# Sums over views and experts on TensorE, experts of the first tile moved into the loop over heads, last value product split

**Profiler page.** How to read it: one execution, slowest core, us unless ns; L and a number is a source line. 1 busy time by engine, 2 the same in 40 slices (tenths; PEclk the granted TensorE clock), 3 DMA queues, 4 the chain that set the end, 5 groups by cost and what they waited for, 6 DMA issues and landing times.

```text
span 121.7 us, 2933 instructions; the slowest of 8 cores (121.0 to 121.7 us)
## 1 busy us (share of the span) xinstructions
PE 107.8 (89%) x1080; PEld 62.1 (51%) x1080; DVE 61.7 (51%) x211; ACT 63.3 (52%) x140; POOL 42.9 (35%) x72
## 2 busy tenths in 40 slices
PE   6999999978978999999999899998999996989251
PEld 2334354434545467576564565665555784563140
DVE  0605691064553254633224638566434753689963
ACT  4102276487353558777555767557423645642720
POOL 8221920639722224224212232354323350112740
PEclk9999999999999999999999999999999999985955
DMA  3999974878988778888765799889770000000001
GB/s 119 218 308 254 286 298 159 245 227 232 315 264 267 192 228 227 279 256 250 213 196 185 222 239 322 220 267 298 224 199 25 5 0 0 3 0 5 0 0 43
DMA packets 12497, 22.19 MB, mean 182 GB/s; under 512 B 1217, under 2 KB 3777, under 8 KB 12354
## 3 DMA queue, kind: packets, MB, share of 16 engines
q1 hardware_dynamic: 12194, 21.55, 60.0%
q10 hardware_dynamic: 288, 0.44, 1.3%
HBM read 12.42 MB, written 9.57 MB: 181 GB/s over the span
## 4 chain that ended last, share of the span: by engine, by line
PE 74%; DVE 14%; issue 5%; ACT 5%; POOL 1%; DVEq 0%; ACTq 0%
PE ps L1057 16%; PE ps L1076 11%; PE ps L1090 7%; PE ps L1034 7%; PE ps L934 6%; PE ps L990 6%; PE ps L962 3%; PE ps L1004 3%; DVE s_sb L719 2%; PE ps L997 2%; ACT raw_sb L483 2%; PE ps L972 2%; PE ps L978 2%; DVE attn L912 1%; PE ps L1130 1%
## 5 line engine op out<-in xcount | busy, mean ns | idle before, releaser
L719 DVE CUSTOM_DVE_ANT_0 s_sb<-ps,bd 128x512 f32<-128x512 f32 x32 | 22.1, 690 | 34.8 <-PE ps L1057 34.8
L387 POOL TENSOR_SCALAR s_sb<-s_sb,s_max 128x512 f32<-128x512 f32 x32 | 22.3, 698 | 45.8 <-DVE s_max L719 45.8
L483 ACT ACTIVATE raw_sb<-ps 128x576 f32<-128x576 f32 x32 | 20.8, 651 | 18.3 <-PE ps L1034 17.4
L1057 PE MATMUL ps<-keys,qu 32*128 32x256 f32 x128 | 23.0, 423 | 4.2 <-DVE s_max L719 1.8
L1034 PE MATMUL ps<-rp,qv 32*128 32x288 f32 x128 | 24.3, 453 | 0.2 <-ACT raw_sb L483 0.2
L489 ACT ACTIVATE prob<-ps 128x512 f32<-128x512 f32 x32 | 18.9, 594 | 7.1 <-PE ps L1076 7.1
L1076 PE MATMUL ps<-wa,s_sb 128*128 128x128 f32 x128 | 20.7, 286 | 0.0
L1076 PEld LDWEIGHTS ps<-wa,s_sb 128*128 128x128 f32 x128 | 13.5, 140 | 11.1 <-issue 6.3
L1057 PEld LDWEIGHTS ps<-keys,qu 32*128 32x128 f32 x128 | 10.3, 183 | 12.4 <-issue 5.7
L1034 PEld LDWEIGHTS ps<-rp,qv 32*128 32x128 f32 x128 | 9.8, 183 | 2.7 <-issue 2.1
L1090 PE MATMUL ps<-prob,v_ext 128*32 128x128 f32 x256 | 8.6, 276 | 0.8 <-ACT prob L489 0.8
(11 more groups left out here) (136 smaller groups left out, 142.6 us busy)
## 6 DMA issues: line engine op xcount, KB each, us to landing
windows<-raw_sb SPq DMA_DIRECT2D x32, 288.0 KB, 3.7
bd<-windows SPq DMA_DIRECT2D x32, 256.0 KB, 4.8
wb<-pack_b SPq DMA_DIRECT2D x1, 1316.0 KB, 11.5
x<-x_all SPq DMA_DIRECT2D x4, 256.0 KB, 7.0
wi<-w_int SPq DMA_DIRECT2D x1, 576.0 KB, 11.5
wa<-pack_a SPq DMA_DIRECT2D x1, 392.0 KB, 5.7
wave<-waves ACTq DMA_DIRECT2D x1, 288.0 KB, 3.3
xo<-x_own SPq DMA_DIRECT2D x1, 192.0 KB, 3.1
```

The lines of the kernel that those rows point to most:

```text
L387: pool.tensor_scalar(s_sb[:, u % S_RING, :], s_sb[:, u % S_RING, :], -1.0, s_max[:, u % (2 * S_RING):u % (2 * S_RING) + 1], ALU.mult, ALU. ...
L483: act.activation(raw_room(u).rearrange("p (a n) -> p a n", a=2), RAW, ACT.Copy).then_inc(S["raw_out"], 1)
L719: dve.tensor_tensor_reduce(s_sb[:, u % S_RING, :].rearrange("p (f n) -> p f n", f=HALVES), SCORE, bd_room(u).rearrange("p (f n) -> p f n", ...
L1057: ins = pe.matmul(SCORE[:, half, :], qu[at, slot, pair, t * P:(t + 1) * P], keys0[at, t, slot, :], start=True, stop=True)
```

**Old kernel.**

| | us |
|---|---|
| median of 3 runs (lowest, highest) | 123.76 (123.66, 123.77) |
| the profiled execution's own time | 123.61 |
| its span on the slowest core (all cores: 121.0 to 121.7) | 121.7 |
| TensorE busy (share) | 107.8 (89%) |
| VectorE busy | 61.7 (51%) |
| ScalarE busy | 63.3 (52%) |
| GpSimd busy | 42.9 (35%) |
| chain of waits that ended last: TensorE, VectorE, issue, ScalarE | 74%, 14%, 5%, 5% |

**Reference program.**

```python
    x = L0_attn_w                                   # (4, 512, 128)
    xn = _layernorm(x, axis=-1)
    s = _L0_attn_ref(xn, ...)
    g = _silu(_L0_ffn_ref(xn, ...))
    x = x + s * g
    xn = _layernorm(x, axis=-1)
    s = _L1_attn_ref(xn, ...)                       # softmax over the 4 batches, per head
    g = _silu(_L1_ffn_ref(xn, ...))                 # top 2 of 8 experts, (x @ Wi[e]) @ Wo[e]
    x = x + s * g
```

**Change tried.** It does five things. The expert weight products go from steps 29 and 31 to 25 and 27, into PSUM bank 1. The experts of tile 0 run at steps 29 and 30 and are gated by ScalarE at steps 30 and 31, with the router of tile 0 two steps earlier; their sum on VectorE stands ahead of the last selection. The last group's value product waits for three heads first, then for the fourth. The exponentials of layer 1 are divided by their total (now a VectorE reduction) before they meet the values; one of the four views is weighed on GpSimd. TensorE sums the weighed views and the gated experts of tile 1 in PSUM, by products with the identity, where the sum of the views comes out transposed. The experts come first in its order.

```diff
@@ -189,7 +189,6 @@
         top = sb("top", [P, TILES, H])
-        pair_sum = sb("pair_sum", [P, TILES, VIEWS // 2, H])
         total = sb("total", [P, TILES, H])
...
@@ -268,6 +267,14 @@
             return raw_sb[:, u % RAW_RING, :]
+
+        def weigh(eng, m):
+
+            t, other = divmod(m, PER_TILE)
+            v = (kv_other[:, t, D:2 * D] if other else qkvr[:, t, 2 * D:3 * D]).rearrange("p (h d) -> p h d", h=H)
+            return eng.tensor_tensor(pv1[:, :, m, :].rearrange("p t (h d) -> p t h d", h=H),
+                                     sc[:, :, m, :].unsqueeze(3).to_broadcast([P, TILES, H, DH]),
+                                     v.unsqueeze(1).to_broadcast([P, TILES, H, DH]), ALU.mult)
...
@@ -399,23 +406,6 @@
-            def softmax_total():
-
-                pool.wait_ge(S["exped1"], 1)
-                done(pool.tensor_tensor(pair_sum[:, :, :, :], sc[:, :, 0:VIEWS // 2, :], sc[:, :, VIEWS // 2:, :], ALU.add))
-                pool.tensor_tensor(total[:, :, :], pair_sum[:, :, 0, :], pair_sum[:, :, 1, :], ALU.add).then_inc(S["total1"], 1)
-
-            def expert_sum(t):
-
-                a = gated[:, t, :].rearrange("p (i n) -> p i n", i=E_CNT // 2)
-                for half in range(2):
-                    pool.wait_ge(S["gated"], E_CNT * t + E_HALF * (half + 1))
-                    done(pool.tensor_tensor(a[:, 2 * half], a[:, 2 * half], a[:, 2 * half + 1], ALU.add))
-                done(pool.tensor_tensor(a[:, 0], a[:, 0], a[:, 2], ALU.add))
-
-                pool.wait_ge(S["moe_sum"], t)
-                pool.tensor_tensor(moe[:, t, :], a[:, 0, 0:D], a[:, 0, D:2 * D], ALU.add).then_inc(S["moe_sum"], 1)
-
             for u in range(BLOCKS):
...
@@ -424,8 +414,9 @@
             router_places(TILES - 1)
-            softmax_total()
-            expert_sum(TILES - 1)
+            pool.wait_ge(S["other_out"], 1)
+            pool.wait_ge(S["scaled1"], 1)
+            weigh(pool, VIEW_POOL).then_inc(S["weighed_pool"], 1)
...
@@ -508,7 +499,7 @@
                 act.wait_ge(S["wc_done"], half + 1)
-                act.activation(wc[:, E_HALF * half:E_HALF * (half + 1), :].rearrange("p e c -> p (e c)"), B(MISC), ACT.Copy)\
+                act.activation(wc[:, E_HALF * half:E_HALF * (half + 1), :].rearrange("p e c -> p (e c)"), B(WC_BANK), ACT.Copy)\
                     .then_inc(S["wc_out"], 1)
...
@@ -553,8 +544,8 @@
             def moe_tanh(t):
-                act.wait_ge(S["moe_sum"], t + 1)
-                act.activation(th1[:, t, :], moe[:, t, :], ACT.Tanh, scale=0.5).then_inc(S["moe_tanh"], 1)
+                act.wait_ge(S["moe_sum" if t == 0 else "moe_total"], 1)
+                act.activation(th1[:, t, :], moe[:, t, :] if t == 0 else B(MOE_SUM)[:, 0:D], ACT.Tanh, scale=0.5).then_inc(S["moe_tanh"], 1)
...
@@ -598,14 +589,14 @@
                     x1T_out(0)
-                if u == STEP_PROJECT + 2:
+                if u == STEP_PROJECT + 1:
                     vr_out(0)
...
                     logit_exp(0)
-            for half in range(E_CNT // E_HALF):
-                gate_experts(0, half)
+                if u - 1 in STEP_EXPERTS:
+                    gate_experts(0, STEP_EXPERTS.index(u - 1))
             x1T_out(1)
...
@@ -616,10 +607,10 @@
                 gate_experts(1, half)
+            moe_tanh(1)
             for t in range(TILES):
...
                 act.activation(attnT[:, t, :], B(ATTN_TURN[t])[:, 0:P], ACT.Copy).then_inc(S["attnT_out"], 1)
-            moe_tanh(1)
...
@@ -814,16 +805,13 @@
                 dve.wait_ge(S["moe_tanh"], t + 1)
-                dve.scalar_tensor_tensor(out=moe[:, t, :], in0=th1[:, t, :], scalar=1.0, in1=moe[:, t, :],
+                dve.scalar_tensor_tensor(out=moe[:, t, :], in0=th1[:, t, :], scalar=1.0, in1=moe[:, t, :] if t == 0 else B(MOE_SUM)[:, 0:D],
                                          op0=ALU.add, op1=ALU.mult).then_inc(S["moe_out"], 1)
...
                 return kv_other[:, t, 0:D] if other else qkvr[:, t, D:2 * D]
-
-            def vals(t, other):
-                return kv_other[:, t, D:2 * D] if other else qkvr[:, t, 2 * D:3 * D]
...
@@ -857,21 +845,22 @@
                     normed1(0)
-                if u == STEP_PROJECT + 1:
+                if u == STEP_PROJECT:
                     qk_out()
...
                 if u == STEP_ROUTER + 2:
+                    router_gate(0, router_choose(0, router_rank(0)))
+                if u == STEP_ROUTER + 3:
                     dve.wait_ge(S["other_out"], 1)
...
             sums(0, 0, PER_TILE, d)
-            router_gate(0, router_choose(0, router_rank(0)))
             last = TILES - 1
+            expert_sum(0)
             select(GROUPS - 1)
...
             normed1(last)
-            expert_sum(0)
...
@@ -886,35 +875,23 @@
             summed = sums(0, PER_TILE, VIEWS, d)
-            ranked = router_rank(last)
             after(summed)
             by_view = sc[:, :, :, :].rearrange("p t m h -> p t h m")
-            peak = mark(dve.tensor_reduce(top[:, :, :], by_view, AX.X, ALU.max))
-            added = router_choose(last, ranked)
-            after(peak)
-            dve.tensor_tensor(sc[:, :, :, :], sc[:, :, :, :], top[:, :, :].unsqueeze(2).to_broadcast([P, TILES, VIEWS, H]),
+            over_views = [P, TILES, VIEWS, H]
+            link(dve.tensor_reduce(top[:, :, :], by_view, AX.X, ALU.max))
+            dve.tensor_tensor(sc[:, :, :, :], sc[:, :, :, :], top[:, :, :].unsqueeze(2).to_broadcast(over_views),
                               ALU.subtract).then_inc(S["shifted1"], 1)
-            router_gate(last, added)
+            router_gate(last, router_choose(last, router_rank(last)))
             dve.wait_ge(S["exped1"], 1)
+            link(dve.tensor_reduce(total[:, :, :], by_view, AX.X, ALU.add))
+            link(dve.reciprocal(total[:, :, :], total[:, :, :]))
+            dve.tensor_tensor(sc[:, :, :, :], sc[:, :, :, :], total[:, :, :].unsqueeze(2).to_broadcast(over_views),
+                              ALU.mult).then_inc(S["scaled1"], 1)
             dve.wait_ge(S["other_out"], TILES)
-
-            for m in range(VIEWS):
-                v = vals(*divmod(m, PER_TILE)).rearrange("p (h d) -> p h d", h=H)
-                ins = dve.tensor_tensor(pv1[:, :, m, :].rearrange("p t (h d) -> p t h d", h=H),
-                                  sc[:, :, m, :].unsqueeze(3).to_broadcast([P, TILES, H, DH]),
-                                  v.unsqueeze(1).to_broadcast([P, TILES, H, DH]), ALU.mult)
-                ready = mark(ins)
-            dve.wait_ge(S["total1"], 1)
-            inverse = mark(dve.reciprocal(total[:, :, :], total[:, :, :]))
-            after(ready)
-            for t in range(TILES):
-                ready = mark(dve.tensor_reduce(attn[:, t, :], pv1[:, t, :, :].rearrange("p m c -> p c m"), AX.X, ALU.add))
-            after(inverse)
-            after(ready)
-            for t in range(TILES):
-                shares = attn[:, t, :].rearrange("p (h d) -> p h d", h=H)
-                dve.tensor_tensor(shares, shares, total[:, t, :].unsqueeze(2).to_broadcast([P, H, DH]), ALU.mult).then_inc(S["attn_done"], 1)
+            dve.wait_ge(S["scaled1"], 1)
+            for m in VIEWS_DVE:
+                weigh(dve, m).then_inc(S["weighed"], 1)
             for t in range(TILES):
...
@@ -1079,16 +1056,22 @@
                 t, h = split_heads(GROUP * i)
-                pe.wait_ge(S["exped"], GROUP * (i + 1))
+                early = GROUP - 1 if i == GROUPS - 1 else GROUP
+                pe.wait_ge(S["exped"], GROUP * i + early)
                 if i >= 1:
...
                     pe.wait_ge(S["ones_set"], PER_TILE * (t + 1) + 1)
-                for c in range(CHUNKS):
-                    for j in range(GROUP):
-                        ins = pe.matmul(B(OUT)[j * OW:(j + 1) * OW, 0:P], v_ext[:, t, c, h + j, :], prob_t(GROUP * i + j)[:, c, :],
-                                        start=(c == 0), stop=(c == CHUNKS - 1))
+                for heads in (range(early), range(early, GROUP)):
+                    if len(heads) == 0:
+                        break
+                    if heads.start:
+                        pe.wait_ge(S["exped"], GROUP * (i + 1))
+                    for c in range(CHUNKS):
+                        for j in heads:
+                            ins = pe.matmul(B(OUT)[j * OW:(j + 1) * OW, 0:P], v_ext[:, t, c, h + j, :], prob_t(GROUP * i + j)[:, c, :],
+                                            start=(c == 0), stop=(c == CHUNKS - 1))
                 ins.then_inc(S["pv_done"], 1)
...
@@ -1120,14 +1103,13 @@
                 if half == 0:
-                    pe.wait_ge(S["qk_out"], 1)
-                    pe.wait_ge(S["vr_out"], 1)
+                    pe.wait_ge(S["raw_out"], BLOCKS)
                 else:
...
                     e = E_HALF * half + j
-                    ins = pe.matmul(B(MISC)[:, j * D:(j + 1) * D], wb[:, WI + e * D:WI + (e + 1) * D], wb[:, WO + e * D:WO + (e + 1) * D],
```

(46 more changed lines are left out.)

**Predicted.** TensorE was taken to bound the loop over heads. Plus 1.9 us up to x1, minus 0.2 for the queries and minus 0.4 for softmax made plus 1.3, raised to 1.5 for clock risk: 125.3 us, range 124.0 to 127.0.

**Outcome.** Run time went up by 2.1%.

The changed kernel takes 126.40 us (126.07 to 126.65 in 4 runs) where the kernel before takes 123.76: the ratio is 1.0214, 95% interval 1.0183 to 1.0245, which is 2.6 us slower. The profiled execution took 126.64 us, with spans of 122.9 to 124.9 us by core.

A forecast was written before the change was run, and what follows sets the result against it.

The forecast's parts named there:

- its main reason: Loop over heads: the change brings more work into the TensorE-limited loop than it takes out; plus 1.9 us at x1.
- TensorE is the limit in the loop: Up to the end of the loop over heads: TensorE busy for all of its 5.00 us from 95 to 100 us.
- The experts of tile 0 were hidden behind the loop: Behind the loop: their 1.88 us ran while VectorE made x1 of tile 1, so they were hidden.
- The last scores 2.5 us later: End of the loop: work moved to steps 25, 27, 29 and 30 delays the last scores by 2.5 us or more.
- The prediction's three terms: In the loop: 0.8 and 1.0 us more from the weight products, 0.9 us from the second half of the experts.
- 0.3 us given back at step 31: Step 31: of the delay of the last scores, 0.3 us comes back there.
- 0.5 us taken by the gating on ScalarE: Ahead of the last two exponentials: ScalarE gates the second half (half of 2.18 us), another 0.5 us.
- Splitting the last value product: End of layer 0's attention: splitting the 1.08 us product leaves a quarter behind the last exponential, minus 0.8 us.
- The queries hardly earlier: Behind x1 of tile 1: VectorE loses tile 0's expert sum, but queries come hardly earlier, minus 0.2 us.
- The softmax stage: Layer 1, gating's start to transposes' end: about 4.7 us instead of 5.05; with possibly faster last products, minus 0.4 us.
- The risk of a slow clock at the identity products: Softmax stage: at a low clock sixteen identity products cost twice as much, up to 2 us more.
- That the moved work, a hidden gain in the split and a shorter softmax stage would make the kernel faster: Whole kernel: loop slack swallows moved work; split, shorter softmax stage and faster clock remain, 122.4 us; chance of faster 0.14.

**Why the kernel became slower, and where the prediction was right and wrong.**

The prediction was 125.3 us with a range of 124.0 to 127.0, slower with a chance of 0.82. The kernel took 126.40 us against 123.76, a ratio of 1.0214. So the direction was right, and so was its main reason; the size was short, 1.5 us of 2.6, mainly by two terms that were wrong.

Stretches below are of core 0. A step is one head of one tile in the loop over heads. The reciprocal is that of the softmax denominators of layer 0 for tile 1; it stands just ahead of x1, the input of layer 1. The products are those of the expert weights, in two halves.

The main cause is TensorE's added work inside the loop over heads, where TensorE is the limit. With the changed loop alone, and nothing else of the change, the kernel took 1.0222 times the time before (2.7 us more). With the products and the experts back in their old places, and all else of the change, it took 1.0023 times (124.3 us against 123.9, with an interval, 0.9998 to 1.0048, that includes no difference). The six steps 25 to 30 took 15.25 us instead of 12.90, with TensorE busy for all of it, and from the start of step 25 to the reciprocal it was 21.61 us instead of 19.28.

- **TensorE is the limit in the loop: right.** The six steps had 0.32 us of idle time between them. Each step grew by what was put in.
- **The experts of tile 0 were hidden behind the loop: right.** They took 1.88 us there while VectorE and GpSimd made x1 of tile 1. Moved into the loop, they make most of the loss: 1.96 us of the 2.33 up to the reciprocal. With the weight products early and the experts still behind the loop the ratio was 1.0047; with the experts in the loop too it was 1.0214.
- **The last scores 2.5 us later: right in size, 2.35 us.** The prediction's three terms add up to 2.7 and not to 2.5. Measured: 0.62 and 0.71 us for the products at steps 25 and 27 (forecast 0.8 and 1.0), 1.05 for the second half of the experts (forecast 0.9), nothing at step 29. The products alone cost 0.4 us up to x1, since step 29 becomes 0.60 us shorter without them; it is the experts that take this back.
- **0.3 us given back at step 31, right; 0.5 us taken by the gating on ScalarE, too much, it is 0.33.** From the last scores to the reciprocal it took 6.33 us with the loop as before, 6.03 with the products alone moved, and 6.36 with the experts moved too. TensorE waits 0.50 us there for the last shift, in the place of products that had been nearly free, and ScalarE gates for 1.13 us ahead of the last two exponentials.
- **Splitting the last value product, so that three heads run ahead of the last exponential, minus 0.8 us: wrong, it is minus 0.05 us.** The prediction took the cost of a quarter as a quarter of the cost. With the product whole again the kernel took 1.0218 times the time before, the stretch up to the reciprocal was 21.66 us instead of 21.61, and the product ended at the same moment within 0.01 us. The last two exponentials end only 0.55 us apart, so three heads can't be done between them. And a head alone runs slowly: some 4 matmuls under way in 0.2 us instead of 15. The Trainium skill, page "TensorE: Matmul & The Clock Gate", section "Part 3: Packing small matmuls — row/col tiling", says that small matmuls in different 32-wide tiles of the array run at the same time. The trace agrees: four heads in four column tiles take 1.08 us together, and with the last one alone the same 32 instructions take 1.55 us.
- **The queries hardly earlier, minus 0.2 us: wrong, they come 0.37 us later.** The prediction put no slower clock there. Before, six of eight cores had the queries' first product 4.79 to 4.81 us after the reciprocal; after, the granted clock was 0.50 in the projections of all eight, and it came after 5.17 us on seven and 5.03 on one. On core 0 the three projections from the own tokens took 1.68 us instead of 0.95. From the reciprocal to the first product with the queries it took 5.17 us instead of 4.80. With TensorE kept busy by products of zeros it was 4.72 us on the four cores that kept the clock. Taking the experts away from behind the loop had left TensorE idle there for about 2 us. In three traces with the experts in the loop 23 of 24 cores took 5.16 us or more; in three with them behind it 17 of 24 took about 4.80. The clock fell in those kernels too, but on most cores too late to delay the queries. What the prediction hoped to gain, VectorE's expert sum, had ended just as the queries came, so that its going gave little: the 4.72 us are 0.08 less than the 4.80 before.
- **The softmax stage, minus 0.4 us: right in sign, minus 0.24 us.** From the queries' product to the end it took 10.49 us instead of 10.73. The products with the identity, which sum experts and views on TensorE, took 2.20 us and 1.95 us, as forecast at full clock. The terms of the forecast (0.3, 2.18 and 2.1) add up to 4.6 and not to 4.7. The last products took 0.71 us instead of 1.26, at a granted clock of 1.00 instead of 0.50. Why removing 1.87 us of reductions from VectorE gave so little is read from the trace and not tested: TensorE takes the views only behind the experts, whose gatings last 2.17 us, and VectorE begins to weigh the views 1.46 us later in the stage, as it divides by the total first.
- **The risk of a slow clock at the identity products, up to 2 us: real, but not in the changed kernel's trace.** There all eight cores had them at full clock. It showed with products and experts back in their old places on one core (3.48 us instead of 2.20), with the products alone moved on two (3.34 and 3.43), and with products of zeros ahead of the projections on four (3.6 us). A core that it fell on took 11.7 to 11.9 us from the queries' product to the end, where the others took 10.4 to 10.5. As the time is that of the slowest core, it hid the gain of the new stage in the profiled execution of the first of these kernels: its slowest core is the one with the slow products.

The sum on core 0, from step 25 on: 2.33 us up to x1, plus 0.37 us, minus 0.24 us, is 2.46 us. In this execution step 25 itself began 0.23 us earlier than before, so the end is 2.23 us later. The slowest core ended later still, at 122.88 us. The terms of the forecast came to 1.3 us, 1.16 us less than these 2.46. The split product accounts for 0.75 us of that, the wait for the queries for 0.57 us (from minus 0.2 to plus 0.37) and the softmax stage for 0.16; the other terms up to x1 came out 0.32 us cheaper than forecast. These 0.32 us, and the 0.2 us that the forecast added for a slow clock at the identity products, which did not come, narrowed the gap by luck. That the moved work, a hidden gain in the split and a shorter softmax stage would make the kernel faster, at 122.4 us, had no support: the loop has no such slack.

**What to carry to other kernels.**

Ask of every piece of work to be moved what it was hidden behind, and whether the new place has idle time on its engine; the experts cost nothing behind the loop and about 2 us inside it (1.96 us up to the reciprocal). Work that is cut into parts does not run at the same rate: read what made it fast, here four heads side by side, before a part is priced. When an engine loses work that kept it busy, look at what its clock does to the work that follows. Where the time is that of the slowest core, read every core: a stretch that is slow on one of eight can set the time.

**What the runs showed of the hardware that was not expected.**

TensorE's clock fell at least once behind the loop on every core of these traces (twice on seven cores of the kernel before and on all eight with the loop alone, the second time in the wait ahead of the last transposes or at its end), and where it fell decided what was slow. It was granted 1.00 or 0.50 (2.4 or 1.2 GHz). In the changed kernel core 0 was at 0.50 from about 107.5 to 114.3 us, through the projections and most of the experts of tile 1, and at full clock for the identity products. The columns are the stretch, its length, the busy time of TensorE, its weight loads, VectorE, ScalarE and GpSimd, TensorE's granted clock, DMA share and GB/s:

```profile
107.00:108.00 1.00, 0.25 (x3) 0.06 (x1) 0.90 (x4) 0.00 (x0) 0.00 (x0) 0.75 0.00 0
108.00:109.00 1.00, 0.00 (x0) 0.00 (x0) 0.07 (x1) 0.00 (x0) 0.74 (x2) 0.50 0.00 0
...
113.00:114.00 1.00, 1.00 (x2) 0.34 (x1) 0.97 (x3) 0.39 (x3) 0.44 (x2) 0.50 0.00 0
114.00:115.00 1.00, 1.00 (x3) 0.22 (x1) 0.93 (x4) 0.01 (x1) 0.00 (x0) 0.83 0.00 0
```

There TensorE had been idle for 0.3 us when the clock fell. On core 0 of the kernel before it fell at 108.9 us, though TensorE was busy:

```profile
106.00:107.00 1.00, 0.90 (x8) 0.71 (x7) 0.09 (x1) 0.71 (x3) 0.74 (x2) 1.00 0.03 8
107.00:108.00 1.00, 0.58 (x3) 0.20 (x2) 1.00 (x2) 0.32 (x3) 0.00 (x0) 1.00 0.00 0
108.00:109.00 1.00, 0.99 (x8) 0.99 (x9) 1.00 (x2) 0.48 (x4) 0.00 (x0) 0.95 0.00 0
```

With seven products of zeros in the idle time, core 2 fell only at about 116.2 us, after 1.8 us of idle time, and its identity products took 3.64 us. Keeping the clock up in one place moved the slow stretch to another, where it cost more: from the reciprocal to the end 16.59 us instead of 15.67. Cores that run the same program fell at different places in one execution (cores 5 to 7 at 108 us in the same run). The Trainium skill, page "TensorE: Matmul & The Clock Gate", section "What's actually happening", says that the window in which activity is watched runs freely and is not tied to the kernel's start; the spread between cores agrees with that, but no run here isolates it.
